# Softmax attention scores on 32 rows of the array, with masks moved off TensorE

**Trace summary.** The page is one execution under the profiler, slowest core; times in us unless marked ns, Lnnn a source line. Parts: engine busy times, 40 slices in busy tenths (PEclk is TensorE's granted clock), DMA queues, the critical chain, the costliest instruction groups (busy, mean ns, idle before and its releaser), DMA issues. The chain is left out here.

```text
span 2418.4 us, 38529 instructions
## 1 busy us (share of the span) xinstructions
PE 1941.1 (80%) x11700; PEld 1421.7 (59%) x11700; DVE 1596.1 (66%) x4248; ACT 1261.8 (52%) x2205; POOL 678.9 (28%) x703
## 2 busy tenths in 40 slices
PE   4999999768555999969999999929954877669990
PEld 3777777545433777746666666527742766547770
DVE  4777777479866555557777777636655766546764
ACT  3666656446333544446666666517755222158773
POOL 2000000149513544410011111125651033322663
PEclk9999999889766999979999999959976999879995
DMA  4011101033103445520011101025632000033553
GB/s 135 23 25 26 30 22 26 18 124 156 41 25 89 139 149 183 175 62 19 23 32 31 30 27 31 23 105 197 211 113 82 5 26 26 27 106 118 202 183 109
DMA packets 94094, 191.91 MB, mean 79 GB/s; under 512 B 15372, under 2 KB 54223, under 8 KB 86816
## 3 DMA queue, kind: packets, MB, share of 16 engines
q1 hardware_dynamic: 75712, 142.38, 18.3%
q0 software_dynamic: 18272, 48.21, 6.2%
HBM read 105.04 MB, written 57.72 MB: 67 GB/s over the span
## 5 line engine op out<-in xcount | busy, mean ns | idle before, releaser
L1043 ACT ACTIVATE L_attn_probs<-L_attn_SE 128x384 f32<-128x384 f32 (+1 forms) x640 | 335.2, 534 | 325.7 <-PE L_attn_SE L847 177.2
L1149 DVE TENSOR_REDUCE L_attn_mx<-L_attn_SM 128x1 f32<-128x256 f32 (+3 forms) x1024 | 398.8, 435 | 123.5 <-PE L_attn_SM L814 60.4
L348 POOL TENSOR_TENSOR rstd<-ve,m_half 128x4 f32<-128x4 f32 x48 | 51.9, 1081 | 1085.2 <-DVE ve L342 1085.0
L823 PE MATMUL L_attn_SE<-L_attn_qm_st,L_attn_k_head 128*128 128x256 f32 (+2 forms) x1024 | 322.2, 382 | 4.2 <-DVE L_attn_qm_st L1169 2.0
L814 PE MATMUL L_attn_SM<-L_attn_k_head,L_attn_q_st 128*128 128x256 f32 (+2 forms) x1024 | 311.8, 379 | 9.8 <-DVE L_attn_mx L1149 9.2
L2699 POOL DMA_INDIRECT token_y<-L_ffn_ytok,L_ffn_home x184 | 196.6, 1068 | 212.6 <-DVE L_ffn_ytok L2910 164.2
L2957 DVE TENSOR_TENSOR L_ffn_h_lo<-L_ffn_h,L_ffn_h_hi 128x512 fp32r<-128x512 f32 x216 | 150.4, 696 | 123.9 <-ACT L_ffn_h_hi L2794 119.6
L814 PEld LDWEIGHTS L_attn_SM<-L_attn_k_head,L_attn_q_st 128*128 128x128 f32 x1024 | 192.2, 195 | 56.0 <-DVE L_attn_mx L1149 29.5
L823 PEld LDWEIGHTS L_attn_SE<-L_attn_qm_st,L_attn_k_head 128*128 128x128 f32 x1024 | 189.1, 195 | 36.2 <-ACT L_attn_probs L1043 20.8
L2793 ACT ACTIVATE L_ffn_h<-L_ffn_H,L_ffn_ew 128x512 f32<-128x512 f32 x216 | 149.7, 693 | 107.2 <-PE L_ffn_H L485 100.3
L889 PE MATMUL L_attn_OT<-L_attn_probs,L_attn_vals 128*32 128x256 f32 (+3 forms) x2048 | 150.5, 400 | 1.3 <-ACT L_attn_probs L1043 1.2
(11 more groups left out here) (430 smaller groups left out, 4750.6 us busy)
## 6 DMA issues: line engine op xcount, KB each, us to landing
L_ffn_ew<-split_w SPq DMA_DIRECT2D x47, 1026.5 KB, 5.4
split_w<-es_both POOLq DMA_DIRECT2D x34, 512.0 KB, 4.8
slot_x<-es_zero SPq DMA_DIRECT2D x8, 2080.0 KB, 10.6
L_attn_k_head<-L_attn_k_st SPq DMA_DIRECT2D x256, 64.0 KB, 2.0
L_ffn_wt<-L_ffn_weight_rows SPq DMA_DIRECT2D x8, 2048.0 KB, 7.1
x_tok<-x_new SPq DMA_DIRECT2D x48, 256.0 KB, 2.3
L_ffn_xs<-slot_x SPq DMA_DIRECT2D x46, 260.0 KB, 4.7
es_raw<-in_L_ffn_w POOLq DMA_DIRECT2D x34, 256.0 KB, 4.6
```

The costliest lines, as they stand in the source:

```text
L823: mm = pe.matmul(SE[s % NSE][:, col:col + nb * P], k_head[g][:, r, a * P:(a + 1) * P], qm_st[g % 2][:, b0 * P:(b0 + nb) * P], start=not wi ...
L1043: act.activation(probs[(g * N + s) % NP][:, lo:hi], SE[s % NSE][:, lo:hi], ACT.Exp).then_inc(exp_done, 1)
L1149: last = dve.tensor_reduce(mx[:, GH * g + r, a:a + 1], SM[s % 2][:, used:used + nu * P], AX.X, ALU.max)
```

**Old kernel.**

- median of 3 runs: 2411.11 us
- profiled execution: 2420.25 us, span 2418.4 us
- TensorE busy: 1941.1 us (80%)
- TensorE weight loads: 1421.7 us (59%)
- VectorE busy: 1596.1 us (66%)
- ScalarE busy: 1261.8 us (52%)
- GpSimd busy: 678.9 us (28%)
- share of the full TensorE clock granted: 0.906

**Computes.**

```python
# first layer: sliding window of 128 keys
rel = arange(S)[:, None] - arange(S)[None, :]
mask = where((rel >= 0) & (rel < 128), 0.0, -1e30)
scores = einsum('bhqd,bhkd->bhqk', q, k) / sqrt(8) + mask
y = einsum('bhqk,bhkd->bhqd', softmax(scores, -1), v)
...
# third layer: causal in chunks of 64, no window
masked = (qb >= kb) & (idx[None, :] - idx[:, None] - 2 * (kb - qb) >= 1)
scores = where(masked, -inf, einsum('bqhd,bkhd->bhqk', q, k) * attn_scale[0])
out = einsum('bhqk,bkhd->bqhd', softmax(scores, -1), v)
```

**Modification.** The zero-padded K copies and their DMAs go. A score product takes only the 32 rows of its head, with `tile_position=(QUAD * r, 0)`. The pieces of a maximum slot alternate with the pieces of the exponential slot, whose head lies in other rows (`ROW_OF_MAX`). The maxima's masks are added on VectorE, by one `tensor_tensor_reduce` with an fp32 mask where there was a `tensor_reduce` (its elementwise result goes back into the PSUM bank). In the first layer the exponentials' masks are not added: GpSimd zeroes the masked entries of `probs` after exp by two `affine_select` per slot, and the products with the values wait for it (`probs_kept`). In the third layer the exponentials' masks stay on TensorE.

```diff
-        k_st = [sb(f"k_st{i}", [P, CH], F32R) for i in range(2)]
-        k_head = [sb(f"k_head{g}", [P, GH, CH], F32R) for g in range(GROUPS)]
+        k_st = [sb(f"k_st{g}", [P, CH], F32R) for g in range(GROUPS)]
+        max_mask = sb("max_mask", [P, MASKED, P])
...
+    ROW_OF_MAX = [2, 3, 1, 0] if windowed else [3, 1, 0, 2]
+    MASKED = 2 if windowed else 4
...
-                        sp.dma_start(k_head[g][rows, r, :].bitcast(F32), k_st[g % 2][rows, :].bitcast(F32)).then_inc(k_placed[g], 16)
...
-                for g in range(GROUPS):
-                    pool.memset(k_head[g][:].bitcast(F32), 0.0).then_inc(zeroed, 1)
...
+                def keep_allowed(c, g, s):
+
+                    pool.wait_ge(exp_done, (c * GROUPS + g) * N + s + 1)
+                    if not isinstance(c, int):
+                        settle(pool, net)
+                    tile = probs[(g * N + s) % NP]
+                    if s < GH:
+                        two = tile[:].rearrange("p (n h k) -> p n h k", h=2, k=P)
+                        own, past = two[:, :, 0, :], two[:, :, 1, :]
+                    else:
+                        own, past = tile[:, P:3 * P].rearrange("p (n k) -> p n k", k=P), tile[:, 3 * P:].unsqueeze(1)
+                    pool.affine_select(own, own, [[0, 2], [1, P]], ALU.is_ge, 0.0, base=0, channel_multiplier=-1)
+                    pool.affine_select(past, past, [[0, past.shape[1]], [-1, P]], ALU.is_gt, 0.0, base=0,
+                                       channel_multiplier=1).then_inc(probs_kept, 1)
+
+                def windowed_body(c, lag, more):
+                    for g in range(GROUPS):
+                        for s in range(N):
+                            keep_allowed(c, g, s)
+                            if g == 2 and s == AT_START + 2 and lag is not None:
+                                norm.pool_root(pool, lag)
...
-                def max_scores(g, s):
-                    r, slot = s // SLOTS, max_slots[s % SLOTS]
-                    for k, (a, b0, nb, col, u0, nu, mk) in enumerate(slot):
-                        mm = pe.matmul(SM[s % 2][:, col:col + nb * P], q_st[g % 2][:, a * P:(a + 1) * P],
-                                       k_head[g][:, r, b0 * P:(b0 + nb) * P], start=not windowed and k == 0,
-                                       stop=windowed and k == len(slot) - 1)
...
+                def head_rows(tile, r, a, nb):
+
+                    return tile[QUAD * r:QUAD * r + QUAD, a * P:(a + nb) * P]
...
+                def max_piece(g, s, k):
+
+                    r, slot = max_head(s), max_slots[s % SLOTS]
+                    if k >= len(slot):
+                        return
+                    a, b0, nb, col, u0, nu, mk = slot[k]
+                    mm = pe.matmul(SM[s % 2][:, col:col + nb * P], head_rows(q_st[g % 2], r, a, 1),
+                                   head_rows(k_st[g], r, b0, nb), start=k == 0, stop=k == len(slot) - 1,
+                                   tile_position=(QUAD * r, 0))
+                    if k == len(slot) - 1:
                         mm.then_inc(smax_full, 1)
...
+                def exp_piece(g, s, k):
+
                     r, slot = s % GH, exp_slots[s // GH]
...
+                    a, b0, nb, col, u0, nu, mk = slot[k]
+                    mm = pe.matmul(SE[s % NSE][:, col:col + nb * P], head_rows(k_st[g], r, a, 1),
+                                   head_rows(qm_st[g % 2], r, b0, nb), start=k == 0,
+                                   stop=windowed and k == len(slot) - 1, tile_position=(QUAD * r, 0))
+                    if windowed and k == len(slot) - 1:
                         mm.then_inc(sexp_full, 1)
 
-                def max_masks(s):
-                    if windowed:
-                        pe.matmul(SM[s % 2][:], net.ident16[:], mask_rows(*MAX_MASK[s % SLOTS]), start=True, stop=False)
-                        return
...
                 def exp_masks(s):
-                    if windowed:
-                        pe.matmul(SE[s % NSE][:], net.ident16[:], mask_rows(*EXP_MASK[s // GH]), start=True, stop=False)
-                        return
...
+                    beside = None
+                    if s == 0:
                         for m in ahead_slots:
                             max_slot(c1, g1, m)
-                        exp_wait(c, g, s)
+                    elif len(ahead_slots):
+                        beside = ahead_slots[0]
+                    exp_wait(c, g, s)
+                    if beside is not None:
+                        max_wait(c1, g1, beside)
+                    for k in range(2):
+                        if beside is not None:
+                            max_piece(g1, beside, k)
+                        exp_piece(g, s, k)
+                    if not windowed:
                         exp_masks(s)
...
-                    pe.wait_ge(exp_done, i * N + (b + 1) * GH)
+                    pe.wait_ge(probs_kept, i * N + (b + 1) * GH)
...
                 def maximum(c, g, s):
-                    r, slot = s // SLOTS, max_slots[s % SLOTS]
+                    r, slot = max_head(s), max_slots[s % SLOTS]
...
+                    if not isinstance(i, int):
+                        settle(dve, net)
                     for a, b0, nb, col, u0, nu, mk in slot:
                         used = col + (u0 - b0) * P
-                        last = dve.tensor_reduce(mx[:, GH * g + r, a:a + 1], SM[s % 2][:, used:used + nu * P],
-                                                 AX.X, ALU.max)
+                        first = MASKED - nu if windowed else 0
+                        last = dve.tensor_tensor_reduce(SM[s % 2][:, used:used + nu * P], SM[s % 2][:, used:used + nu * P],
+                                                        max_mask[:, first:first + nu, :].rearrange("p n k -> p (n k)"),
+                                                        1.0, NEG * 2, ALU.add, ALU.max,
+                                                        mx[:, GH * g + r, a:a + 1])
                     last.then_inc(smax_read, 1)
```

More of the change, by code:

```diff
@@ L596, in softmax_attention @@
     if windowed:
-        MASKS, MAX_MASK, EXP_MASK = 6, [(0, 1), (1, 0)], [(4, 0), (3, 1)]
+        MASKS = 6
         max_slots = [[(0, 0, 2, 0, 0, 1, [(0, 0)]), (1, 0, 2, 256, 0, 2, [(1, 256), (0, 384)])],
@@ L613, in softmax_attention, with max_head @@
     NSE = 3
+    ROW_OF_MAX = [2, 3, 1, 0] if windowed else [3, 1, 0, 2]
+    MASKED = 2 if windowed else 4
+    def max_head(s):
+        return ROW_OF_MAX[s // SLOTS]
     NV = N // GH
@@ L685, in softmax_attention @@
         A, B = BANK["A"], BANK["B"]
-        masks_loaded, zeroed = sem("masks_loaded"), sem("zeroed")
+        masks_loaded, zeroed, mask_made = sem("masks_loaded"), sem("zeroed"), sem("mask_made")
         full = {b: sem(f"full_{b}") for b in "AB"}
@@ L691, in softmax_attention @@
         split_ready = sem("split_ready")
-        k_placed = [sem(f"k_placed{g}") for g in range(GROUPS)]
         smax_full, smax_read = sem("smax_full"), sem("smax_read")
@@ L695, in softmax_attention @@
         sexp_full, exp_done, pv_done = sem("sexp_full"), sem("exp_done"), sem("pv_done")
+        probs_kept = sem("probs_kept") if windowed else exp_done
         ot_read, rden_ready, attn_hi = sem("ot_read"), sem("rden_ready"), sem("attn_hi")
@@ L712, in _ @@
             def _(sp):
[L713 to L720, removed]
-                        sp.dma_start(k_head[g][rows, r, :].bitcast(F32), k_st[g % 2][rows, :].bitcast(F32)).then_inc(k_placed[g], 16)
                 def before():
-                    place(0, 0)
-                    place(0, 1)
+                    pass
                 def body(c, lag, more):
-                    for g in range(GROUPS):
[L729 to L732, removed]
+                    if lag is not None:
+                        norm.sp_save(sp, lag)
                 def after():
@@ L753, in _ @@
                         pool.dma_start(net.raw[layer][:], net.dram[layer][part]).then_inc(net.raw_loaded[layer], 16)
+                def keep_allowed(c, g, s):
[17 more added lines that the diff above has]
+                                norm.pool_root(pool, lag)
                 if gate is None:
-                    each(pool, lambda c: norm.pool_root(pool, c))
+                    chunks(pool, lambda: None, windowed_body, lambda: norm.pool_root(pool, NC - 1), first=FIRST)
                 else:
@@ L794, in max_wait @@
                         pe.wait_ge(split_ready, 2 * i + 2)
-                        pe.wait_ge(k_placed[g], 16 * GH * (c + 1))
                     if not start(i) or s >= 2:
@@ L818, in max_scores @@
                         mm.then_inc(smax_full, 1)
-                def exp_scores(g, s):
+                def exp_piece(g, s, k):
                     r, slot = s % GH, exp_slots[s // GH]
[L822 to L825, removed]
-                    if windowed:
-                        mm.then_inc(sexp_full, 1)
@@ L840, in exp_masks @@
```

(42 more changed lines are left out.)

**Estimate beforehand.** TensorE bounded both softmax layers; after the change VectorE would be next. Savings of 33 us (first layer) and 31 us (third), some 64 us less a few for waits, gave 2355 us, 8 in 10 between 2270 and 2440.

**Outcome.** New time over old: 1.1149, so slower.

The changed kernel takes 2685.81 us (2683.37 to 2721.42, 4 runs) against 2414.9 us for the kernel before: a ratio of 1.1149 (95% interval 1.1049 to 1.125), 11.5% slower (the two medians as they stand give 1.112). The forecast was 2355 us, faster. The profiled execution has a span of 2682.2 us, TensorE busy 2193.8 us (82%), VectorE 1650.7 us (62%), ScalarE 1267.0 us (47%), GpSimd 843.6 us (31%), and a mean granted TensorE clock of 0.734 where it was 0.906.

What follows compares the result with a forecast made beforehand.

Steps and rivals of the forecast that it cites:

- TensorE sets the pace, at clock 1.00: Both softmax layers before the change: TensorE busy 117.18 and 116.03 of 120 us, at clock 1.00.
- TensorE's term: TensorE after the change: near 1.2 us per first-layer slot and 1.15 us per third-layer slot.
- VectorE's 1.45 and 1.2 us: VectorE after the change, next to bound: about 1.45 us per first-layer slot, 1.2 us per third-layer slot.
- about 0.1 us more per operation: VectorE's masked reductions: some 0.1 us added per operation for the sum leaving beside its product and an extra semaphore step.
- GpSimd was given 0.8 to 1.6 us: First layer: two 256-element selections per slot on GpSimd, 0.4 to 0.8 us each, 0.8 to 1.6 us per slot.
- The rival named in the prediction: First layer: selections of 0.95 us each, GpSimd 1.9 us per slot, 77 us lost, about 2457 us; slower had chance 0.21.
- the named side: The whole kernel coming out slower than before, chance 0.21.
- 33 and 31 us: Savings: (1.60 - 1.47) x 256 = 33 us in the first layer, (1.32 - 1.24) x 384 = 31 us in the third.
- the forecast had 1.47: First layer's slot after the change: 1.47 us, from 1.60 us before.

**Why the prediction was wrong.**

**The main cause.** TensorE lost its clock to the 32-row scores. They cost 271 us: with the score products over all 128 rows again (and the zero-padded copies of K that they need), and everything else of the change kept, the kernel took 2414.93 us against 2685.81 us, and 0.9978 of the kernel before (0.9956 to 1.0001). With 32-row scores the granted clock averages 0.57 in the first layer and 0.63 in the third; with full-row scores it is 0.97 to 1.00 in the loops of both.

How much of the 271 us is the clock can be read off one piece of work that three traces share: the last of three projection products and the four scores of a first-layer slot, from the start of the one to the start of what follows. Where nothing else holds it up, it took 0.70 us with full-row scores at full clock (200.24 to 200.94), 0.76 us with 32-row scores at full clock (250.93 to 251.69) and 1.28 us with 32-row scores at half clock (202.84 to 204.12); the medians over the first layer are 0.80 us (69 places), 0.94 us (12) and 1.28 us (59). So the clock is the larger part of what was lost there: 0.52 of 0.58 us by the undisturbed places, 0.34 of 0.48 us by the medians. The changes between full array and bands, about as many at full clock in a kernel with full-row scores, cost 60 us (2475.08 us); in the changed kernel the two bands that run side by side save some of that again, so the 60 us can't simply be taken off the 271. No kernel had 32-row scores and nothing else at a full clock throughout.

**"TensorE sets the pace, at clock 1.00".** The prediction read this off the kernel before. The first half was right, and is why it hurt. The second was carried over to the changed kernel without a price, and that is the step that failed: TensorE's term of 1.2 us per first-layer slot and 1.15 us per third-layer slot, put below VectorE's 1.45 and 1.2 us, so that VectorE was to set the pace and TensorE's term stayed out of the sum. Measured were 1.97 us a slot in the first layer's loop and 1.75 us over the third layer (671.1 us for 384 slots), with TensorE busy 95% of the time or more. Within the changed kernel a slot that starts at half clock takes 1.98 to 1.99 us in either layer; one that starts at full clock takes 1.41 us in the first (46 slots) and 1.30 us in the third (131 slots), where the kernel with full-row scores has 1.48 and 1.31 us over the whole layers. So the narrowed scores were no slower where the clock was full, as far as these stretches stand for the rest: they come back at the same place of each sequence, 10 us in every 61 in the first layer. The busy share gave no warning: TensorE was busy for 96% of the time at 0.54, and for only 83% at 0.97 in the kernel with full-row scores.

The Trainium skill, in "TensorE: Matmul & The Clock Gate", section "What's actually happening", says that the gate sets the rate by how busy the array has been recently, and that its setting is one of two. The two levels agree with the trace, which has 20 us of the third layer at 1.00 and 40 us at 0.50. "Busy" in the sense of the profile's busy time doesn't agree: with the scores alone narrowed in the kernel before, TensorE was busy 120 of 120 us in a stretch of the third layer and was granted 0.50.

**What lowered the clock.** Not the other engines: VectorE (103 of 120 us) and GpSimd (59 of 120 us) were busiest in the kernel with full-row scores, at clock 0.97 to 0.99. Not the changes between bands and array alone: 1280 of them, with full-row scores, left it at 0.96 to 1.00. Not the two bands side by side: with the scores narrowed in the kernel before and masks between them, no two bands overlapped, and the third layer averaged 0.50. What remains is that the products use a quarter of the rows, and it can be reversed: with 896 useless 512-column products on all rows added, the first layer's clock rose from 0.54 and 0.59 to 0.95 and 0.93, and the kernel took 2620.57 us, 65 us less. The same products on 32 rows brought 0.71 to 0.78 and 2718.04 us. It is a matter of the mix: with the scores alone narrowed in the kernel before, the first layer, where 512-column masks on all rows stand beside the scores, kept 0.83 to 0.99. What share of full-row work is enough, these runs don't show.

**The changes between modes.** The prediction had no term for them. With the scores alone narrowed in the kernel before, a mask and two scores took 0.74 us at full clock against 0.46 us, and 0.23 us pass ahead of the scores without a weight load; with a change on each side of every pair of scores, and half the clock in the third layer, that kernel took 3201.22 us. In the changed kernel, which changes less often, the term is smaller: 0.76 us against 0.70 us for the piece above. The Trainium skill, in "TensorEngine Tiling (Array Packing)", section "Key Properties", says that changing the tiling mode, though not just the tile, drains the engine; the gap of 0.23 us ahead of the band's weight load in that kernel agrees with it.

**The masks on VectorE and GpSimd.** These terms were somewhat high, on the safe side. The forecast gave VectorE 1.45 us per first-layer slot, from 1.22 us before and about 0.1 us more per operation, a figure that no row supported; with full-row scores it had 1.31 us (206 us for 157 slots), 0.09 us more for two operations. GpSimd was given 0.8 to 1.6 us and had 0.75 us with its other work (118 us for 157 slots). In the changed kernel a selection took 418 ns and a masked maximum 457 ns, plus 142 ns to read its accumulator. The rival named in the prediction, selections of 0.95 us that make GpSimd the slowest, was not what happened: in the first layer's loop GpSimd sat idle 147.4 of 240 us for ScalarE. That the time came out on the named side was not that rival's doing.

**The gain that was left.** Taking the masks off TensorE and alternating the scores, with full rows, gave 17 us in the first layer and took 14 us in the third, each from one profiled execution. The forecast had 33 and 31 us. In the first layer's loop the slot became 1.53 us where the forecast had 1.47; TensorE then waits for VectorE's maxima (23.0 of 240 us). Why the third lost was not tested; there VectorE is busy 94.48 of 120 us.

**What to carry to other kernels.**

A product on a quarter of the rows is no lighter on time than one on all of them unless a second runs beside it, and even then it may cost TensorE its clock: here the step from 128 to 32 rows cost 271 us, although many of the scores ran beside one another. Before narrowing products in a kernel whose TensorE is at its full clock and sets the pace, work out as the bad case what all of TensorE's work there takes at half the clock. As each change between narrow and full products costs a gap, fewer and longer runs of one kind should be cheaper; no run here tried that.

When a changed kernel is slower, look at the granted clock beside the busy share first: TensorE at 0.54 was busy 96% of the time here and passed 61 slots in the time of 75.

**What the runs showed of the hardware.**

- Useless full-row work made the kernel faster: 896 added products of 512 columns, 65 us less than the changed kernel, clock 0.54 to 0.95 in a stretch of the first layer.
- Products on zero-padded rows count as full ones: with three quarters of the rows of K at zero the clock was 0.97 to 1.00; with the same rows left out, 0.54 and 0.59 in the first layer's loop.
- TensorE runs two bands side by side even when both products of one are issued ahead of those of the other: starts 0.01 us apart without alternation in the code, and 2693.39 us against 2685.81 us (on two chips).
- A masked maximum in one VectorE operation takes two records: 457 ns for 256 columns, against 416 ns for the plain reduction, and 142 ns for the accumulator, which the next operation overlaps (it starts with the read, at 203.93 us of the changed kernel).
- At full clock four 256-column scores took 0.43 us as two pairs of 32-row bands side by side (with the gap behind them), and at least 0.47 us on all rows one after another: a second band of equal length saved 0.04 us here, far from half.
